# Fp32 token sums and attention output, biases by matmul, and keys and values rotated from PSUM, in a three-block kernel

## The edit

- The biases of K, V and the attention output are loaded as rows, split in fp16, and added by one more matmul against a matrix that holds a constant; the passes of VectorE and GpSimd that added them are gone.
- K and V are rotated by VectorE straight from PSUM for all four rows. Before, VectorE rotated one row, GpSimd three, from biased copies in SBUF. ScalarE takes the norms from PSUM too.
- The token sums use fp32 products against an fp32 column of weights; the attention output uses fp32 queries and an fp32 W_out. The splits of both, and of W_out, are gone.
- The queries of group 0 are computed row by row, 128 columns at a time; those of group 1 still for both rows.
- GpSimd no longer makes low parts of weights; VectorE makes those of two more pieces. Two clearing passes (kx, Qx) move from GpSimd to VectorE's start. x of group 1 is loaded after the four K and V pieces of the weights.

```diff
-        w_out = region_a[:, n_in:].rearrange("p (a k n) -> p a k n", a=2, k=KC)
+        w_out = region_a[:, n_in:].bitcast(F32).rearrange("p (k n) -> p k n", k=KC)
...
-        rot = [[t.rearrange("p (i h n) -> p i h n", i=2, h=2) for t in (part_b(7), r1)] for r1 in (ffn_scratch[:, 0:1024], part_b(4))]
+        bias_stage = ffn_scratch
+        rot = [t.rearrange("p (i h n) -> p i h n", i=2, h=2) for t in (part_b(7), part_b(1))]
...
-        slot_of = [0, 1, 2, 3, 5, 6, 7, 8, 4, 9, 10, 11, 4, 13, 12, 13, 12, 14, 15, 4, 14]
+        slot_of = [0, 1, 2, 3, 5, 6, 7, 8, 9, 10, 11, 4, 13, 12, 13, 12, 14, 15, 4, 14]
...
+            for at in (0, 32):
+                sp.dma_start(bias_stage[at:at + 1, 0:2 * D], b_kv_d.unsqueeze(0)).then_inc(s_bias, 16)
+                sp.dma_start(bias_stage[at:at + 1, 2 * D:], b_out_d.unsqueeze(0)).then_inc(s_bias, 16)
             sp.dma_start(cols[:, :], cols_d).then_inc(s_cols, 16)
             sp.dma_start(X[:, 0, :, :], x_d[0:GB].rearrange("b s d -> s b d")).then_inc(x_in[0], 16)
             for i in range(KC):
                 load_piece(i)
-                if i == 1:
-                    sp.dma_start(X[:, 1, :, :], x_d[GB:2 * GB].rearrange("b s d -> s b d")).then_inc(x_in[1], 16)
-            sp.dma_start(bkv[:, :], b_kv_d.partition_broadcast(P)).then_inc(s_bkv, 16)
-            for i in range(KC, W_OUT):
+            sp.dma_start(X[:, 1, :, :], x_d[GB:2 * GB].rearrange("b s d -> s b d")).then_inc(x_in[1], 16)
+            sp.dma_start(rope[:, :, :], rope_d).then_inc(s_rope, 16)
...
+            sp.dma_start(w_out[:, :, :], w_out_d.rearrange("(k p) n -> p k n", p=P)).then_inc(s_w_out, 16)
...
-            pool.memset(kx[:, :, :, :, :], 0.0).then_inc(s_pconst, 1)
-            pool.memset(Qx[0], 0.0).then_inc(s_pconst, 1)
-
-            pool.wait_ge(s_rope, 16)
+
             l1.begin(0)
             token_weights(0, 0)
-            rotate_parts(0, 1)
-            rotate_sum(0, 1)
             token_weights(0, 1)
             l1.end()
...
-            for part in (1, 2):
-                low_weights(W_OUT + 4, part, 4)
-            rotate_parts(1, 0)
-            rotate_sum(1, 0)
             token_weights(1, 0)
-            low_weights(W_OUT + 4, 3, 4)
-            low_weights(W_OUT + 5)
-
-            wait_split(pool, W_OUT + 5)
-            rotate_parts(1, 1)
-            rotate_sum(1, 1)
             token_weights(1, 1)
             l1.end()
-            add_bout(1, 0)
-            add_bout(1, 1)
...
+            act.wait_ge(s_bias, 16 * 4)
+            act.wait_ge(s_const, N_CONST)
+            for at in (0, 32):
+                act.activation(bias_rows[at:at + 1, :], bias_stage[at:at + 1, :], ACT.Copy, scale=SX).then_inc(s_bias_hi, 1)
...
+                act.wait_ge(kv_ps.sem, kv_ps.count(g, b + 1))
+                act.activation(KV[g][:, b, 1, ROT:], KV_B[g][b][0][:, ROT:], ACT.Copy).then_inc(k_kept.sem, 1)
                 for o in range(2):
-                    act.activation(junk[g], KV[g][:, b, o, :], ACT.Square, accum_out=ss[:, g, b, o:o + 1]).then_inc(norms.sem, 1)
+                    if o:
+
+                        act.wait_ge(v_turned.sem, v_turned.count(g, b + 1))
+                    act.activation(junk[g], KV_B[g][b][o][:, :], ACT.Square, scale=1.0 / (SX * SW), accum_out=ss[:, g, b, o:o + 1]).then_inc(norms.sem, 1)
                     act.wait_ge(norms.sem, norms.count(g, 2 * b + o + 1))
-            def high_product(g, b):
-                act.wait_ge(pr_rdy[b].sem, pr_rdy[b].count(g))
-                act.wait_ge(wn_rdy.sem, wn_rdy.count(g, b + 1))
-                act.activation(prs[g][:, b, 0, :], KV[g][:, b, 0, :], ACT.Copy, scale=wn[:, g, b:b + 1]).then_inc(pr_hi.sem, 1)
...
             high_query(0, 0)
-            high_weights(W_OUT + 4)
+            kv_norms(1, 0)
+            make_base(1)
             second_queries(0, 0)
             high_query(0, 1)
-            kv_norms(1, 0)
-            make_base(1)
-            scale_weights(W_OUT + 5)
-            high_weights(W_OUT + 5)
+            high_weights(B1T)
+            high_weights(W1)
+            kv_norms(1, 1)
             second_queries(0, 1)
-
-            wait_split(act, W_OUT + 5)
-            high_product(1, 0)
             high_values(0, 0)
             high_values(0, 1)
-            kv_norms(1, 1)
-            high_weights(W_OUT + 6)
-            high_weights(W_OUT + 7)
+            high_weights(W1 + 1)
+            high_weights(W1 + 2)
             for n in range(GB * KVH):
...
+            dve.memset(bias_rows[:, :], 0.0).then_inc(s_const, 1)
+            dve.memset(kx[:, :, :, :, :], 0.0).then_inc(s_const, 1)
+            dve.memset(Qx[0], 0.0).then_inc(s_const, 1)
...
-            def bias_kv(g, b):
-                dve.wait_ge(s_bkv, 16)
+            def low_bias():
+
+                dve.wait_ge(s_bias_hi, 2)
+                dve.scalar_tensor_tensor(bias_rows[32:33, :], bias_stage[32:33, :], SX, bias_rows[32:33, :], ALU.mult, ALU.subtract).then_inc(s_bias_lo, 1)
+
+            def multiply_kv(g, b):
+
+                dve.wait_ge(s_rope, 16)
                 dve.wait_ge(kv_ps.sem, kv_ps.count(g, b + 1))
-                for h in range(2):
-                    dve.scalar_tensor_tensor(KV[g][:, b, h, :], KV_B[g][b][h][:, :], 1.0 / (SX * SW), bkv[:, h * D:(h + 1) * D], ALU.mult, ALU.add).then_inc(kv_rdy.sem, 1)
-
-            def rotate(g, b):
-
-                dve.wait_ge(s_rope, 16)
-                kv = KV[g][:, b, :, 0:ROT]
-                by_cos, by_sin = rot[g][b][:, 0], rot[g][b][:, 1]
-                dve.wait_ge(kv_rdy.sem, kv_rdy.count(g, 2 * (b + 1)))
-                turned.begin(g)
-                turned.step(dve.tensor_tensor(by_cos, kv, cos.unsqueeze(1).to_broadcast([P, 2, ROT]), ALU.mult))
-                for o in range(2):
-                    turned.step(dve.tensor_tensor(by_sin[:, :, o::2], KV[g][:, b, :, 1 - o:ROT:2],
-                                                  sin[:, o::2].unsqueeze(1).to_broadcast([P, 2, ROT // 2]), ALU.mult))
-                dve.wait_ge(dve_rot.sem, dve_rot.count(g))
-
-                dve.wait_ge(norms.sem, norms.count(g, 2 * (b + 1)))
-                dve.tensor_tensor(kv, by_cos, by_sin, ALU.add).then_inc(rot_done[b].sem, 1)
-                dve.wait_ge(rot_done[b].sem, rot_done[b].count(g))
-                dve.tensor_tensor(KV[g][:, b, 0, :], KV[g][:, b, 0, :], KV[g][:, b, 1, :], ALU.mult).then_inc(pr_rdy[b].sem, 1)
-
-            def low_product(g, b):
-                dve.wait_ge(pr_hi.sem, pr_hi.count(g, b + 1))
-                dve.scalar_tensor_tensor(prs[g][:, b, 1, :], KV[g][:, b, 0, :], wn[:, g, b:b + 1], prs[g][:, b, 0, :], ALU.mult, ALU.subtract).then_inc(pr_lo.sem, 1)
+                by_cos, by_sin = rot[b][:, 0], rot[b][:, 1]
+
+                def turn_half(h):
+                    half = KV_B[g][b][h]
+                    turned.step(dve.tensor_tensor(by_cos[:, h], half[:, 0:ROT], cos, ALU.mult))
+                    for o in range(2):
+                        turned.step(dve.tensor_tensor(by_sin[:, h, o::2], half[:, 1 - o:ROT:2], sin[:, o::2], ALU.mult))
+
+                turn_half(1)
+                dve.wait_ge(turned.sig.sem, turned.sig.count(g, turned.n))
+                dve.memset(fence[:, 0:1], 0.0).then_inc(v_turned.sem, 1)
+
+                dve.wait_ge(norms.sem, norms.count(g, 2 * b + 1))
+                turn_half(0)
+                dve.wait_ge(turned.sig.sem, turned.sig.count(g, turned.n))
+                turned.step(dve.tensor_tensor(by_cos, by_cos, by_sin, ALU.add))
+                dve.wait_ge(norms.sem, norms.count(g, 2 * b + 2))
+                dve.tensor_tensor(KV[g][:, b, 0, ROT:], KV_B[g][b][1][:, ROT:], KV[g][:, b, 1, ROT:], ALU.mult).then_inc(kv_used.sem, 1)
+                dve.wait_ge(turned.sig.sem, turned.sig.count(g, turned.n))
+                dve.wait_ge(kv_used.sem, kv_used.count(g, b + 1))
+                dve.tensor_tensor(KV[g][:, b, 0, 0:ROT], by_cos[:, 0, :], by_cos[:, 1, :], ALU.mult).then_inc(pr_rdy.sem, 1)
...
-                l1.link(dve.tensor_scalar(asum[:, g, b, :], A_B[g][:, b * KC:(b + 1) * KC],
-                                          (1.0 - IDENTITY_WEIGHT) / SA, IDENTITY_WEIGHT, ALU.mult, ALU.add))
-                l1.link(dve.tensor_scalar(acol[:, g, b, :], asum[:, g, b, :], SQ / (SX * SW), None, ALU.mult))
-                dve.scalar_tensor_tensor(bqa[:, g, b, :], asum[:, g, b, :], SQ, bq, ALU.mult, ALU.mult).then_inc(a_rdy.sem, 1)
-
-            def split_qa(g, b):
-                bs = slice(b * S, (b + 1) * S)
-                dve.wait_ge(qa_rdy.sem, qa_rdy.count(g, KC * (b + 1)))
-                dve.tensor_copy(qas[g][:, 0, :, bs], QA[g][:, b]).then_inc(qa_hi.sem, 1)
-                dve.wait_ge(qa_hi.sem, qa_hi.count(g, b + 1))
-                dve.tensor_tensor(qas[g][:, 1, :, bs], QA[g][:, b], qas[g][:, 0, :, bs], ALU.subtract).then_inc(qa_lo.sem, 1)
...
-            bias_kv(0, 0)
             l1.begin(0)
-            rotate(0, 0)
```

(128 more changed lines are left out.)

178 lines of the change are left out of this document (51 added, 127 removed).

## What the kernel has to compute

```python
Xn = _layernorm(X, gamma, beta)
QKV = Xn @ W_in + b_in
Q, K, V = jnp.split(QKV, 3, axis=-1)
K = _rotary(K, ROT_DIM)                                # first 256 of 512 columns
V = _rotary(V, ROT_DIM)
A = jnp.sum(_cos_sim(K) * _cos_sim(V), axis=-2)        # a sum over the 128 tokens
A = (1.0 - IDENTITY_WEIGHT) * A + IDENTITY_WEIGHT
Y = A[:, None, :] * Q
Y = Y @ W_out + b_out
return Y + X
```

## Baseline

| what | value |
|---|---|
| median of 3 runs | 288.13 us (287.73 to 289.01) |
| profiled execution, its own time | 287.05 us |
| its span on the slowest core, and on all cores | 285.1 us; 276.1 to 285.1 us |
| busy in the span: PE, DVE, ACT, POOL | 79%, 76%, 53%, 39% |
| mean granted TensorE clock, by core | 0.888 to 0.926 |

### One profiled run, no edit

How to read it: one execution, slowest core, us unless ns; L and a number is a source line. 1 busy time by engine, 2 the same in 40 slices (tenths; PEclk the granted TensorE clock), 3 DMA queues, 4 the chain that set the end, 5 groups by cost and what they waited for, 6 DMA issues and landing times.

```text
span 285.1 us, 5561 instructions; the slowest of 8 cores (276.1 to 285.1 us)
## 1 busy us (share of the span) xinstructions
PE 225.2 (79%) x2070; PEld 152.5 (53%) x2070; DVE 216.0 (76%) x416; ACT 150.3 (53%) x294; POOL 111.7 (39%) x130
## 2 busy tenths in 40 slices
PE   7674996797644496889678986969779979999993
PEld 7633563255512254378567763536535756777751
DVE  2779897789989999786799989787973656544463
ACT  2682863858548762135977655557500445444440
POOL 1695398289997343120212123354610012111120
PEclk9995989799955557799999998899959999999997
DMA  6998319750034002059022000000000100000002
GB/s 180 321 317 215 60 17 244 168 146 2 16 135 168 0 2 55 2 136 277 33 68 81 4 1 6 0 0 2 3 11 28 38 0 3 2 0 2 0 0 76
DMA packets 15722, 20.12 MB, mean 71 GB/s; under 512 B 8784, under 2 KB 9808, under 8 KB 15056
## 3 DMA queue, kind: packets, MB, share of 16 engines
q1 hardware_dynamic: 15696, 19.77, 24.3%
HBM read 18.38 MB, written 1.31 MB: 69 GB/s over the span
## 4 chain that ended last, share of the span: by engine, by line
PE 34%; DVE 28%; issue 12%; ACT 8%; POOL 7%; DMA 6%; SPq 2%; DVEq 1%; ACTq 0%; POOLq 0%
PE bank L1681 12%; PE bank L1638 7%; DMA region_b<-in_w_in 4%; PE bank L1503 3%; DVE negm L1044 3%; DMA hs<-in_w1t 2%; POOL ffn_scratch L619 2%; PE bank L1452 2%; DVE OUT L958 2%; DVE w L936 2%; DVE ffn_scratch L1164 2%; DVE ffn_scratch L1158 2%; DVE ffn_scratch L1062 2%; DVE KV L1060 1%; PE bank L1417 1%
## 5 line engine op out<-in xcount | busy, mean ns | idle before, releaser
L619 POOL TENSOR_TENSOR ffn_scratch<-ffn_scratch 128x256 f16<-128x256 f32 x32 | 23.5, 734 | 97.5 <-ACT ffn_scratch L807 97.5
L800 ACT ACTIVATE OUT<-bank,cols 128x256 f32<-128x256 f32 x64 | 29.9, 469 | 42.1 <-PE bank L1644 24.4
L1681 PE MATMUL bank<-w_in_and_w_out_then_w,hs 128*128 128x512 f16 x192 | 50.9, 401 | 0.7 <-DVE w_in_and_w_out_then_w L936 0.7
L1638 PE MATMUL bank<-xnT_then_h3T,w 128*128 128x256 f16 x384 | 46.5, 273 | 0.1
L1638 PEld LDWEIGHTS bank<-xnT_then_h3T,w 128*128 128x128 f16 x384 | 37.3, 98 | 6.8 <-issue 0.3
L1168 DVE TENSOR_TENSOR hs<-ffn_scratch,hs 128x256 f16<-128x256 f32 x32 | 20.9, 653 | 25.8 <-ACT hs L809 25.7
L1681 PEld LDWEIGHTS bank<-w_in_and_w_out_then_w,hs 128*128 128x128 f16 x192 | 18.3, 103 | 17.8 <-issue 4.2
L1044 DVE TENSOR_REDUCE negm<-bank 128x4 f32<-128x512 f32 x32 | 20.7, 682 | 0.5 <-PE bank L1556 0.4
L1643 PE MATMUL bank<-zT,lb1h 128*128 128x256 f16 x64 | 16.5, 273 | 2.1 <-ACT OUT L800 1.5
L936 DVE SCALAR_TENSOR_TENSOR w_in_and_w_out_then_w<-region_b,w_in_and_w_out_then_w 128x1024 f16<-128x1024 f32 (+2 forms) x13 | 16.4, 1269 | 1.0 <-ACT w_in_and_w_out_then_w L698 1.0
L1644 PE MATMUL bank<-zT,lb1l 128*128 128x256 f16 x64 | 16.5, 273 | 0.0
(11 more groups left out here) (231 smaller groups left out, 599.1 us busy)
## 6 DMA issues: line engine op xcount, KB each, us to landing
hs<-in_w1t SPq DMA_DIRECT2D x4, 1024.0 KB, 7.0
region_b<-in_w2t SPq DMA_DIRECT2D x4, 1024.0 KB, 9.1
X<-in_x SPq DMA_DIRECT2D x2, 512.0 KB, 6.6
hs<-in_w_in SPq DMA_DIRECT2D x2, 512.0 KB, 6.5
region_b<-in_w_in SPq DMA_DIRECT2D x2, 512.0 KB, 10.4
region_b<-in_w_out SPq DMA_DIRECT2D x1, 1024.0 KB, 15.6
region_b<-in_b1t SPq DMA_DIRECT2D x2, 512.0 KB, 6.1
out_x<-OUT SPq DMA_DIRECT2D x4, 256.0 KB, 2.7
```

The lines of the kernel that those rows point to most:

```text
L619: pool.tensor_tensor(t2s[:, s, 1, :], T2[:, s, :], t2s[:, s, 0, :], ALU.subtract).then_inc(t2_lo.sem, 1)
L800: act.activation(out[:, c % 2, :], HB[g][c][:, 0:T], ACT.Gelu_apprx_tanh, bias=b1c[:, c:c + 1], scale=1.0 / (SX * SW)).then_inc(done.sem, 1)
L1638: mm(HB[g][c][:, 0:T], w1[:, wp, k, cs], h3T[:, xp, k, :], start=(k == 0 and (xp, wp) == PASSES[0]), stop=False, skip_group_check=True)
L1681: mm(bank[:, :], hs[:, xp, c, b * S:(b + 1) * S], w2[:, wp, c, :], start=(c == 0 and (xp, wp) == PASSES[0]), stop=False, skip_group_check= ...
```

## A guess before measuring

VectorE's in-order list, then one W1 load, was taken as the limit up to about 100 us. Exponentials about 12 us later, some 5 saved in them, about 1 for fp32: +6 to +8, so 294 us, range 283 to 303.

## Timing with the edit

| | before | after |
|---|---|---|
| median | 287.93 us (4 runs, 286.04 to 289.01) | 306.03 us (4 runs, 305.64 to 306.47) |
| profiled execution: time, slowest span | 287.05, 285.1 us | 305.83, 304.0 us |
| spans of the 8 cores | 276.1 to 285.1 us | 299.3 to 304.0 us |
| mean granted clock, by core | 0.888 to 0.926 | 0.824 to 0.845 |

A forecast was written before the change was run, and what follows sets the result against it.

The forecast's parts named there:

- the low clock: Up to about 100 us, where VectorE is the limit: TensorE waits at half its clock; no time was added for it.
- VectorE's list and the split of the maxima: Row 0's maxima: some 21 us removed from VectorE, 18 added, some still ahead; split at about 81, 8 to 9 later.
- The rotations: VectorE's work ahead of the split of row 0's maxima: four rotations added, of about 3.8 us each.
- that stretching: Two normalizations beside GpSimd, 6.20 us against 1.00, removed; loading x of group 1 behind the weights spends most of the gain.
- The W1 buffer: Ahead of the exponentials: buffer freed by VectorE's low part, not GpSimd's; 3 to 4 us more, start about 12 later.
- Less work among the exponentials: In the exponentials: VectorE saves some 5 us of low products and splits.
- Queries by row: Ahead of the second attention output: 128 columns cost TensorE some 6 us more; output about 2 us later.
- attention outputs 10 us earlier: Strongest way to the other side: TensorE's idle time is filled, time 282 us; faster had chance 0.23.
- The fp32 products: Attention output computed in fp32: adds about 1 us.
- The schedule's sum: Whole kernel: later exponentials, less the saving in them, plus fp32 attention output, give +6 to +8 us.

## Afterwards

### Why the direction was right and the time too low

**The main cause.** The changed kernel is 18 us slower (306.0 against 287.9 us), and about two thirds of that is TensorE's clock. In one execution of it a pair of cores had a mean granted clock of 0.92 to 0.93 and took 288.5 and 290.7 us; the other six, at 0.83 to 0.84, took 299.0 to 303.4. Between the slowest of either kind lie 12.7 us. The rest, about 6 us, lies between 290.7 and the 285.1 us of the slowest core before, and is the schedule. The split is good to some 3 us, since only these two cores of the changed kernel were ever seen at the higher clock: with the bias rows at zero, with a quarter of the attention output left out, or with K and V from the high halves alone, executions with all eight cores at the higher clock had a slowest core of 290.8 to 293.3 us.

**The step that failed** is one that the prediction never wrote down: every TensorE duration was taken at the clock of the kernel before, and a lower one was put at nothing. It named the low clock only as something seen while TensorE waits. But on 43 of 44 pairs of cores the changed kernel ran at the low level. Its TensorE works through the first block with hardly a gap, from 20 to 60 us busy 38.2 of 40 at a clock of 0.81, where a core at the higher clock had 0.97. The halves of the K and V projection, 12 matmuls each, took 3.15 us at that clock and 2.60 at the other. The loss is 5.7 us at the second attention output, 8.7 at the first exponential, 14.1 at the end.

**What brings the low clock** stays open. It came with the changed kernel more often than with the kernel before in the same set of executions (27 pairs of 28 against 22 of 44), so the change has a part in it. The number of matmuls alone does not set it: with the bias rows at zero, the low halves of two weight pieces back on GpSimd and three pieces of work at their former places in the lists, the same matmuls had 8 low pairs of 32 in the same set. Leaving out the low halves of K and V gave 0 of 16 and 294.6 us, and filling TensorE's gaps in the kernel before with products of an identity gave 2 of 20 and a time 1% lower, but both in a set where the unaltered kernel before had only 1 of 32. Whether the fp32 products, the data or the density counts was not told apart.

**VectorE's list and the split of the maxima**, forecast 8 to 9 us later. At the higher clock it came 6.5 us later (72.5 to 78.9), and what was named stands ahead of it in VectorE's list: two rotations and the low part of the adapter matrix B1. The rotations took 3.2 us each, not 3.8. That is against a core before on which clearing passes of GpSimd had stretched two normalizations to 6.20 us. The forecast took that stretching for a gain of the change, and the gain came: on all 16 traced cores of the changed kernel the two took 1.00 us. But it is one only for such cores. Against a core before without the stretching (span 277.4 us) the split came 12.6 us later and the end 11.1; the time goes by the slowest core, and so by the stretched ones.

**The W1 buffer** (the load ahead of the exponentials waits until VectorE has made one more low part), forecast to add 3 to 4 us, so that the exponentials start 12 us later. The chain shows the mechanism step by step: low part of W1 (2.2 us), load (4.8 to 6.0), ScalarE's high part, exponentials. It added 3.6, and they started 10.1 us later at the higher clock. With the low parts made by GpSimd again they started 2.3 us earlier (90.5 us, the same core), but the spans at the higher clock stayed at 290.

**Less work among the exponentials**, forecast 5 us: measured 4.8 (the delay falls from 10.1 us at the first exponential to 5.3 at the normalization behind them).

**Queries by row** (128 columns at a time instead of 256), forecast 6 us more of TensorE: wrong. The two rows took 6.3 us together at the lower clock and 5.4 at the higher, against 5.9 busy before. Half the columns took about half the time, and the second attention output came 0.4 us earlier at the higher clock than on a core before with the stretched normalizations, not 2 us later. Nor did the way to a faster kernel come about that the prediction named, attention outputs 10 us earlier.

**What was not forecast**: a late start. ScalarE and VectorE make the bias rows first, so the K and V projection starts at 20 to 22 us instead of 15 to 17. TensorE's former idle times took up most of that by the second attention output. With the bias rows left at zero it started at 17.0 to 18.3 us and that output came at 53.1 to 56.2 us instead of 56.4 to 56.9, but the spans at the higher clock had a median of 290 again. Only three edits together (the bias rows, the two low parts back on GpSimd, and the first query's low part, the last rotation and the token sums of group 1 at their former places in the lists) brought cores at the higher clock to a median of 285.1 us.

**The fp32 products**, forecast 1 us: an attention output took 3.43 us in fp32 at the higher clock, where 12 fp16 matmuls of that width took 2.60, so some 0.8 us for each of the two rows in the chain of waits. With one of its four chunks left out the cores at the higher clock had 290.1 us, nothing less; those at the low clock had 298.1 against 302.

The schedule's sum, +6 to +8 us, met +5.6 between the slowest cores at the higher clock, and 294 us would have been near the mark for it. Part of that is luck: the 6 us for the queries did not come, and a late start that nobody had forecast did. As a time for all eight cores it left out the larger term.

### What to carry to other kernels

Look at the view of the cores before comparing anything: if one kernel has no core at the other's clock, the medians compare two clocks and not two schedules, and an edit judged by the median may only have moved the share of low-clock pairs. When a change makes TensorE busier in a program on all cores, price its matmuls also at the lower rate that some stretch of a trace shows, and give that case its own chance. And a delay that stands early is worth what the last wait leaves of it: each of three edits alone showed nothing in the spans at the higher clock (290 us, though against two cores only), and together they took off about 4.5 us.

### What the runs showed of the hardware

- TensorE's granted clock had a ceiling of 0.81 on some pairs of cores from about 30 to 180 us, while other pairs of the same die and execution reached 1.00. In the kernel with the three edits together a pair had it only behind 180 us (0.83, with 1.00 from 135 to 180 us). The changed kernel cost 12 to 14 us more under it, its variants with one edit 8 to 9. In the kernel before, the medians of cores differ by 4 us or less and not always in that direction.
- The low ceiling was seen far more often in the kernel before when the executions around it were the changed kernel's and its variant's with three edits (22 pairs of 44) than when they were of the filled kernel and of the high halves alone (1 of 32).
- A clearing pass of GpSimd (4096 fp16 columns, 3.5 us) that starts while VectorE normalizes from SBUF to SBUF holds it up: 6.20 us for two instructions that took 1.00 elsewhere. In the kernel before it is a race between cores: where GpSimd came 3 us later the core took 276 to 279 us, where they met 284 to 285. The Trainium skill, SBUF — State Buffer, section SBUF: two separate sides, calls the port that the two engines share an exclusive lock, kept for the whole instruction; the trace agrees, the second normalization ending just after both clearing passes.
- A fp32 matmul of 512 columns took 0.86 us at the higher clock (3.43 us for four) and 1.05 at the lower; 12 fp16 ones of the same width took 2.60 and 3.15.
